# Moving the last sums of a chunk one slot earlier on TensorE and its additions one step later on VectorE

## What was changed

The last two pieces of sums stand in slots 2 and 3 of the next chunk, and the additions ahead of the second scan of step 6 and not of step 5. Nothing else is different.

```diff
         Y_BANK, PAIRS = 6, 3
-        SUM_SLOTS = {6: (0, 0), 8: (0, 1), 9: (1, 0), 11: (1, 1), NSTEP + 3: (2, 0), NSTEP + 4: (2, 1)}
+        SUM_SLOTS = {6: (0, 0), 8: (0, 1), 9: (1, 0), 11: (1, 1), NSTEP + 2: (2, 0), NSTEP + 3: (2, 1)}
```

```diff
                         for a in range(2):
-                            if s == 5 and a == 1 and not ch.first:
+                            if s == 6 and a == 1 and not ch.first:
                                 kk, c = (ch.kk, ch.c - 1) if kind else (ch.kk - 1, NCH - 1)
                                 add_sums(Chunk(ch.b, kk, c))
```

## The computation

```python
def step(hst, inp):
    u_t, d_t, B_t, C_t = inp
    hst = hst * jnp.exp(d_t[..., None] * A) + (d_t * u_t)[..., None] * B_t[:, :, None, :]
    return (hst, jnp.einsum('bkdn,bkn->bkd', hst, C_t))
h0 = jnp.zeros((Bsz, K, D_INNER, D_STATE), jnp.float32)
_, yL = jax.lax.scan(step, h0, (uL, dL, BL, CL))
ys = jnp.moveaxis(yL, 0, -1) + Dk[None, :, :, None] * xs
```

## Where the time went without the edit

| | |
|---|---|
| median of 3 runs | 11887.85 us (11880.13 to 11912.28) |
| the profiled execution | 11903.69 us, its span 11901.9 us |
| TensorE busy | 9752.2 us, 82% |
| VectorE busy | 8643.2 us, 73% |
| GpSimd busy | 7880.6 us, 66% |
| ScalarE busy | 6499.6 us, 55% |
| mean granted TensorE clock | 0.896 of full speed |

### One profiled run, no edit

The page is one execution under the profiler, slowest core; times in us unless marked ns, Lnnn a source line. Parts: engine busy times, 40 slices in busy tenths (PEclk is TensorE's granted clock), DMA queues, the critical chain, the costliest instruction groups (busy, mean ns, idle before and its releaser), DMA issues.

```text
span 11901.9 us, 500467 instructions
## 1 busy us (share of the span) xinstructions
PE 9752.2 (82%) x224288; PEld 5219.9 (44%) x224288; DVE 8643.2 (73%) x8404; ACT 6499.6 (55%) x9893; POOL 7880.6 (66%) x4027
## 2 busy tenths in 40 slices
PE   7888888888888888888888888888887888888887
PEld 3444344443444434444344443444434444344443
DVE  4878658886588865888567885688856888568885
ACT  4555545555455554555455555555545555455554
POOL 3777637776477754777547775577745777457774
PEclk9989889898989989999898998899988999888998
DMA  3444224442244422444234451344413444134541
GB/s 93 132 132 133 76 71 132 132 135 74 74 135 134 136 65 80 134 133 138 60 88 132 132 139 54 95 134 139 132 44 102 134 132 137 39 104 132 138 134 36
DMA packets 853330, 1301.52 MB, mean 109 GB/s; under 512 B 517231, under 2 KB 518800, under 8 KB 785148
## 3 DMA queue, kind: packets, MB, share of 16 engines
q1 hardware_dynamic: 752892, 1135.15, 34.0%
q10 hardware_dynamic: 98304, 134.35, 4.4%
HBM read 832.67 MB, written 33.55 MB: 73 GB/s over the span
## 4 chain that ended last, share of the span: by engine, by line
PE 57%; issue 15%; DVE 10%; ACT 9%; POOL 5%; SPq 1%; ACTq 1%; DMA 1%; POOLq 1%; DVEq 0%
PE ps L1026 24%; PE ps L1049 17%; DVE arena L1398 7%; PE ps L944 5%; ACT arena L681 5%; PE ps L969 3%; PE ps L974 2%; ACT L625 2%; PE ps L996 2%; POOL arena L494 2%; ACT arena L625 1%; POOL arena L511 1%; SPq L408 1%; POOL arena L519 1%; PE ps L985 1%
## 5 line engine op out<-in xcount | busy, mean ns | idle before, releaser
L1398 DVE TENSOR_TENSOR_SCAN arena<-arena,ps 128x512 f32<-128x512 f32 x6144 | 7279.3, 1251 | 928.7 <-PE ps L1026 750.2
L494 POOL TENSOR_TENSOR arena<-arena 128x1024 f32<-128x1024 f32 x3072 | 6658.3, 2180 | 1924.3 <-DVE arena L1398 1438.3
L681 ACT ACTIVATE arena<-arena,negA 128x512 f32<-128x512 f32 x6144 | 3931.7, 712 | 2690.6 <-PE ps L1049 2248.8
L1026 PE MATMUL ps<-arena 64*32 64x128 f32 x196608 | 4065.1, 297 | 1617.5 <-DVE arena L1398 934.0
L1026 PEld LDWEIGHTS ps<-arena 64*32 64x32 f32 x196608 | 3182.6, 112 | 3232.9 <-issue 3201.8
L1049 PE MATMUL ps<-arena,gather 128*32 128x512 f32 x12288 | 2352.3, 652 | 76.2 <-issue 49.1
L479 POOL TENSOR_TENSOR arena<-arena,u_hi 128x512 f32<-128x512 f32 x256 | 326.4, 1275 | 928.6 <-ACT arena L625 927.7
L944 PE MATMUL ps<-arena,wconv 96*64 96x512 f32 (+1 forms) x2304 | 828.3, 625 | 23.7 <-issue 23.7
L649 ACT ACTIVATE arena<-ps 128x256 f32<-128x256 f32 (+1 forms) x512 | 250.5, 491 | 1089.9 <-PE ps L996 1044.2
L1049 PEld LDWEIGHTS ps<-arena,gather 128*32 128x32 f32 x12288 | 392.9, 114 | 932.5 <-issue 872.9
L969 PE MATMUL ps<-u_lo,xw_lo 128*128 128x512 f32 x1024 | 603.7, 672 | 66.9 <-SPq L164 47.1
(11 more groups left out here) (155 smaller groups left out, 5932.8 us busy)
## 6 DMA issues: line engine op xcount, KB each, us to landing
arena<-b_runs SPq DMA_DIRECT2D x512, 1024.0 KB, 7.1
arena<-arena SPq DMA_DIRECT2D x4096, 64.0 KB
arena<-c_rows SPq DMA_DIRECT2D x2048, 128.0 KB, 3.5
arena<-arena ACTq DMA_DIRECT2D x2048, 64.0 KB
arena<-in_x SPq DMA_DIRECT2D x128, 192.0 KB, 2.6
out_tokens<-arena SPq DMA_DIRECT2D x64, 192.0 KB, 2.4
c_rows<-arena SPq DMA_DIRECT2D x256, 32.0 KB, 3.9
b_runs<-arena SPq DMA_DIRECT2D x512, 16.0 KB
```

The lines of the kernel that those rows point to most:

```text
L494: pool.tensor_tensor(ch.weighed(s)[:, :, flip], ch.span(s)[:, :, flip], c_row[:, :, flip], ALU.mult).then_inc(weighted, 1)
L681: act.activation(ch.span(s, a), delta_rep[:, g, :], ACT.Exp, scale=negA[:, ch.k, i:i + 1]).then_inc(decay_ready, 1)
L1026: mm = pe.matmul(to, du_t[ch.par][rows, k, g * CW:(g + 1) * CW], spots[rows, j, :, :], start=True, stop=True)
L1398: dve.tensor_tensor_scan(ch.span(s, a)[:, flip], ch.span(s, a)[:, flip], drive(ch.drive_in(s))[:, :, a][:, flip], before, ALU.mult, ALU.ad ...
```

## Forecast, written ahead of the run

No engine alone was the bound, but a ring of scan, fill, sum and addition between VectorE and TensorE. 950 - 137 + 100 - 75 = 838 us off 11903.7, and 15.8 us to the median, gave 11050, range 10850 to 11320.

## Timing with the edit

Faster: a run takes 7.2% less time than it did.

The changed kernel takes 11038.65 us (median of 4 runs, 11023.04 to 11060.22), the kernel before 11890.38 us; the ratio is 0.928, with a 95% interval of 0.926 to 0.930. The profiled execution took 11060.22 us with a span of 11058.4, 843 us less than the 11901.9 of before. Run again beside three experiments, the unaltered kernel gave 0.927 (0.924 to 0.930).

The account below looks back on a forecast made before the run.

Parts of the forecast that it names:

- main term: VectorE's waits ahead of its additions for TensorE's sums would go, 950 us.
- Waits removed: VectorE's additions no longer wait for TensorE's sums: 981.0 us less 31 for the eight that stay, 950 us.
- sign of being wrong: Additions still wait, or the scans' waits for fills (line 1026) grow by as much as the additions lose.
- Fill 5 later: On TensorE, sums (2, 0) ahead of fill 5 delay it 0.55 us a chunk; 137 us back, bounds 0 and 298.
- The check that went with it: Fill 5 on TensorE would no longer wait for line 625, the softplus; these waits were 142.9 us.
- The clock: TensorE's fill 9 and sums (0, 0) run more at the upper clock; 100 us gained, bounds 0 and 434.
- Stalls: TensorE's stalls on fills, 503.1 us, grow by 0.3 us a chunk: 75 us lost, bounds 0 and 503.
- I take nothing: Delta and C loads move only 1.9 us, GpSimd starts 1.8 us later but catches up; no cost, bound 0.8 us a chunk.
- Starved: Rival: TensorE's stalls on the fills double, 503 us more, so 310 us remain and 11578 us; chance 0.13.
- All comes free: Rival: TensorE's clock stays up and refills keep pace, 1247 us gained, so 10641 us; chance 0.17.
- Slower: Rival: sums (2, 0) ahead of fill 5 wait for GpSimd's last multiplication and hold TensorE; 12136 us; chance 0.05.

Follow-up runs that it names:

- The two halves: The kernel before with only the sums moved, 11471.8 us, 0.963; and with only the additions moved, 11358.71 us, 0.952.

## Review

### Why the prediction was right

The forecast was 11050 us and the time is 11038.65; 838 us were forecast and 852 came. The main term held, and the smaller ones were off and nearly cancelled: that the sum came within 12 us is luck; the main term, which carries it, is not.

- **Waits removed, 950 us.** 981.0 - 55.4 = 926 us went from VectorE's additions. The order of scan, sums and additions was as worked out: in the chunk shown the additions follow the scan at once. Fill 9 begins 2.9 us earlier on the mean and not 3.7, and VectorE's scans wait 145 us more for fills, so a part of the 926 us was given back; the prediction's sign of being wrong, a growth as large as the loss, did not come.
- **Fill 5 later, 0.55 us a chunk.** It is 0.69 us. The check that went with it failed: the fills still wait 118.2 us for softplus (142.9 before), since softplus itself comes 0.55 us later, behind decays of step 4 that wait for delta.
- **The clock, 100 us of 434.** Fill 9 and the sums (0, 0) became 0.79 + 0.81 = 1.6 us a chunk shorter, nearer to the upper end than to the quarter I took. What that is worth within the new kernel was not measured apart; in the kernel before, giving back 1.16 us a chunk was worth 64 us (0.3% to 0.75%), with the rest lost to fill 10's wait and other waits.
- **Stalls, 75 us.** They rose by 150 us, from 503.1 to 652.7 (606.1 when the kernel ran again, a rise of 103). The term was half of what the first trace shows. One reading under it was wrong: the 1.1 us inside fills 5 and 6 of the chunk of before are no stall but the lower clock. The matmuls of these fills follow each other without idle time, most take 412 ns where they take 272 at the full clock, and the granted clock of the stretch, third column from the right, is 0.72:

```profile
3919.50:3925.50 6.00, 5.78 (x204) 4.29 (x208) 2.14 (x2) 2.74 (x4) 5.77 (x4) 0.72 0.26 49
```

That the other stalls are refills of TensorE's instructions, which the prediction left open, has support now. Counting all TensorE instructions in order, every stall above 0.5 us ahead of a matmul that waits for nothing stands at the places 192 to 199 of a run of 256, 378 in the trace of before and 530 in that of after. All of them end 2.1 to 3.2 us after a packet of q8 began, and 454672 instructions in 1776 packets are 256 each. So the section "Instruction fetch mechanics" of the Trainium skill's page "Runtime: NRT & Kernel Launch" is right about blocks of 256 and not, here, about the fetch being hidden.
- **The queue behind step 9's decays, "I take nothing".** This step failed. Three things were wrong in it. ScalarE's four issues began 0.8 us later in the chunk shown (61.24 - 46.14 = 15.1 us into it, 22.17 - 07.87 = 14.3 before) and took 3.32 us and not 2.51, so the decays of step 8 began 18.2 us into a chunk on the mean, 0.4 us earlier and not 1.9 (18.66 before). GpSimd's start moved by 3.8 us and not 1.8. And the loads of delta, named as moving only in part, were not followed to the decays of step 4 that need them. That closes a ring which took 11% of the chain with SyncE's issues alone. Its price is some 0.5% when eased by order alone, and up to 1.3 or 1.4% when SyncE's issues are cut to four and the load of B is moved.
- **The rivals.** "Starved" had the right mechanism at under a third of its size (150 us of 503). "All comes free" is answered by the same stalls and the second ring. "Slower" by GpSimd's last multiplication did not show: TensorE's wait for line 494 at the sums is 59.1 us.

What stays open: how the 843 us divide between waits, clock and stalls within the changed kernel. The two halves add to more than the whole, so shares can't be given to them. Nor was a kernel tried with the load of B moved alone, or one in which TensorE has fewer instructions, which would price the stalls directly.

### What to carry to other kernels

When a wait on one engine goes, walk the freed time through every queue that starts the next round, the queues of DMA issues as well: what is bound to an instruction that did not move earlier becomes late by as much as the round shrinks. Place an addition or an eviction not where its input is produced but where its engine arrives after it with other work in between; one slot earlier for the producer and one step later for the consumer brought 7.2%, either alone 3.7% or 4.8%. And removing work from a queue also moves all that stands behind it, so look at what the next large transfer will run beside.

### What the runs showed of the hardware

- Stalls of TensorE above 0.5 us with nothing to wait for all lie at one place in each 256 instructions, half of them above 1.2 us in the kernel before and the longest 4.5, and all end 2.1 to 3.2 us after an instruction packet began. They were longer where a 1 MB load ran beside dense small matmuls, 3.49 us in the chunk shown, and moving that load alone made 2.7%.
- Behind pauses of 2.83 us ahead of fill 8 and 0.79 us ahead of fill 9 (means), fill 9 ran mostly at the lower clock of 1.2 GHz in 200 of 208 chunks; with the additions moved alone, a single pause of 1.62 us ahead of fill 9 left it mostly at the upper clock in 206. Filling the longer pause with idle work brings the clock back (mean 0.896 to 0.941), but the time by only 0.5%.
- Sixteen issues of 64 KB on SyncE's queue take 11.5 us, about 0.72 us each; four of 256 KB take 3.55. A detour of the same data through DRAM cost more than it saved.
